# Attention: turned x drained by one scalar copy, its parts made on GpSimd, rows in order 0, 1, 2, 3

### What does this kernel compute?

```python
def _L0_attn_ref(hidden_states, w_q, w_kv, w_proj, b_proj):   # 16 heads of 32, one k and one v head for all
    q = hidden_states @ w_q.T
    k, v = jnp.split(hidden_states @ w_kv.T, 2, axis=-1)
    q = q.reshape(B, S, N_HEADS, HEAD_DIM).transpose(0, 2, 1, 3)
    q = apply_rotary(q * scale_w, pos, xscale)
    k = apply_rotary(k * scale_w, pos, 1.0 / xscale)
    attn = jnp.einsum('bnih,bjh->bnij', q, k)
    attn = jnp.where(causal, -jnp.finfo(attn.dtype).max, attn)
    attn = jax.nn.softmax(attn, axis=-1)
    out = jnp.einsum('bnij,bjd->bind', attn, v)
    return out.reshape(B, S, N_HEADS * HEAD_DIM) @ w_proj.T + b_proj

x = x + 0.5 * _L0_ffn_ref(_layernorm(x), w_gate, w_up, w_down)
x = x + _L0_attn_ref(_layernorm(x), w_q, w_kv, w_proj, b_proj)
x = x + 0.5 * _L0_ffn_ref(_layernorm(x), w_gate, w_up, w_down)
```

### What was edited?

A turned x tile of batches 2 to 7 is copied by ScalarE to a new buffer, xt_raw, with one place; its PSUM bank counts as free when that copy is done, and GpSimd makes xnt_h and xnt_l from the buffer one after the other. The rows of a group come in the order 0, 1, 2, 3. The q and output projections move from steps 1, 3, 5, 7, 9, 11, 13, 15 to 1, 2, 5, 6, 9, 10, 13, 14, the rotations with them; q is turned one tile in each of the steps 10 to 13 instead of two in 10 and 12; GpSimd adds the bias in step 1 instead of 11; and ScalarE drains kv before the last exponentials of step 0 instead of at the start of step 1.

```diff
--- before.py
+++ after.py
@@ -116,6 +116,7 @@
     qrot = place("qrot", [P, TT, D], F32)
     qraw = place("qraw", [P, 2, D], F32)
     qtmp = place("qtmp", [P, D], F32)
+    xt_raw = place("xt_raw", [P, KD, P], F32)
     qt = place("qt", [P, NHG, S], F32)
     causal = place("causal", [P, S], F32)
     probs = place("probs", [P, 3, HG, S], F32)
@@ -153,6 +154,7 @@
         rstd_step = sem("rstd_step")
         xn_done = sem("xn_done")
         xn_turned = sem("xn_turned")
+        xt_copied = sem("xt_copied")
         xnt_h_done = sem("xnt_h_done")
         xnt_done = sem("xnt_done")
 
@@ -654,13 +656,13 @@
             SLOTS = 4
             x4 = x_sb[:, :, :, :].rearrange("p a (b t) d -> p (a b) t d", t=TT)
             AHEAD = 3
-            ORDER = (3, 0, 2, 1)
+            ORDER = (0, 1, 2, 3)
             ON_VECTOR = ((), (1,), (1,), (1, 3))
-            TURN_X, TURN_KV, TURN_K, TURN_Q = {11: 0, 12: 1, 13: 2, 14: 3}, 1, 4, {10: (0, 1), 12: (2, 3)}
-            PROJECT = {0: ("kv", 0), 1: ("q", 0), 3: ("q", 1), 5: ("q", 2), 7: ("q", 3),
-                       9: ("out", 0), 11: ("out", 1), 13: ("out", 2), 15: ("out", 3)}
+            TURN_X, TURN_KV, TURN_K, TURN_Q = {11: 0, 12: 1, 13: 2, 14: 3}, 1, 4, {10: 0, 11: 1, 12: 2, 13: 3}
+            PROJECT = {0: ("kv", 0), 1: ("q", 0), 2: ("q", 1), 5: ("q", 2), 6: ("q", 3),
+                       9: ("out", 0), 10: ("out", 1), 13: ("out", 2), 14: ("out", 3)}
             STATS = {3: 0, 5: 1, 7: 2, 8: 3}
-            ROTATE = {2: 0, 4: 1, 6: 2, 8: 3}
+            ROTATE = {2: 0, 3: 1, 6: 2, 7: 3}
 
             def row_of(K):
                 return ORDER[K % TT]
@@ -739,8 +741,8 @@
                         next_turn("kvt", nxt)
                     if k == TURN_K:
                         next_turn("k", nxt)
-                    for hg in TURN_Q.get(k, ()):
-                        next_turn("qt", nxt, hg)
+                    if k in TURN_Q:
+                        next_turn("qt", nxt, TURN_Q[k])
 
             with nc.Block() as blk:
                 @blk.sync
@@ -815,6 +817,14 @@
                         g.wait_ge(att_h_done, G + 1)
                         g.tensor_tensor(l_of[:, G % NHG], att[:, :], h_of[:, G % NHG].bitcast(F32), ALU.subtract).then_inc(att_l_done, 1)
 
+                    def part_x(B, t):
+                        tok = slice(t * P, (t + 1) * P)
+                        g.wait_ge(xt_copied, (B - 2) * TT + t + 1)
+                        g.tensor_copy(xnt_h[:, 0, :, tok], xt_raw[:, :, :]).then_inc(xnt_h_done, 1)
+                        g.wait_ge(xnt_h_done, (B + m0) * TT + t + 1)
+                        g.tensor_tensor(xnt_l[:, 0, :, tok], xt_raw[:, :, :], xnt_h[:, 0, :, tok].bitcast(F32), ALU.subtract
+                                        ).then_inc(xnt_done, 1)
+
                     def step(K):
                         B, k = divmod(K, UNITS)
                         nxt = B + 1
@@ -825,9 +835,11 @@
                         if nxt < BATCHES:
                             if k in ROTATE:
                                 rotate_q(nxt, ROTATE[k])
-                            if k == 11:
+                            if k == 1:
                                 for t in range(TT):
                                     add_bias(nxt, t)
+                        if nxt + 1 < BATCHES and k - 1 in TURN_X:
+                            part_x(nxt + 1, TURN_X[k - 1])
                         if k == 9 and nxt + 1 < BATCHES:
                             ln_gpsimd(g, nxt + 1 + m0, 0)
 
@@ -861,7 +873,10 @@
                         return bank_of[key]
 
                     def turn_x(B, t):
-                        ps = take_turn(("x", B, t), xnt_done, (B + m0) * TT + t + 1)
+                        if B < 2:
+                            ps = take_turn(("x", B, t), xnt_done, (B + m0) * TT + t + 1)
+                        else:
+                            ps = take_turn(("x", B, t), xt_copied, (B - 2) * TT + t + 1)
                         ln_turn(pe, B + m0, t, ps)
 
                     def project_kv(B):
@@ -1004,8 +1019,8 @@
                         if K + AHEAD < ALL:
                             scores(K + AHEAD)
                         if nxt < BATCHES:
-                            for hg in TURN_Q.get(k, ()):
-                                turn_q(nxt, hg)
+                            if k in TURN_Q:
+                                turn_q(nxt, TURN_Q[k])
 
                     for t in range(TT):
                         turn_x(0, t)
@@ -1052,6 +1067,11 @@
                     def hi_x(B, t):
                         ln_hi(a, B + m0, 0, t, bank_of["x", B, t])
 
+                    def copy_x(B, t):
+                        a.wait_ge(xn_turned, (B + m0) * TT + t + 3)
+                        a.wait_ge(xnt_done, (B + m0) * TT + t)
+                        a.copy(xt_raw[:, :, :], bank_of["x", B, t][:, :].rearrange("p (k n) -> p k n", k=KD)).then_inc(xt_copied, 1)
+
                     def exps(K, s):
                         if K >= ALL:
                             return
@@ -1080,17 +1100,15 @@
                         nxt = B + 1
                         mine = [j for j in range(row_of(K) + 1) if by_scalar(row_of(K), j)]
                         if nxt < BATCHES:
-                            if k == TURN_KV:
-                                drain_kv(nxt)
                             if k == TURN_KV + 1:
                                 drain_kvtok(nxt)
                             if k == TURN_K + 1:
                                 drain_k(nxt)
                         if nxt + 1 < BATCHES and k - 1 in TURN_X:
-                            hi_x(nxt + 1, TURN_X[k - 1])
+                            copy_x(nxt + 1, TURN_X[k - 1])
                         if nxt < BATCHES:
-                            for hg in TURN_Q.get(k - 1, ()):
-                                drain_q(nxt, hg)
+                            if k - 1 in TURN_Q:
+                                drain_q(nxt, TURN_Q[k - 1])
                         if k % TT == 0 and K > 0:
                             drain_sums(K // TT - 1)
                         exps(K + 1, 2)
@@ -1098,6 +1116,8 @@
                         exps(K + 1, 3)
                         if 2 in mine:
                             copy_turned(K, 2)
+                        if k == TURN_KV - 1 and nxt < BATCHES:
+                            drain_kv(nxt)
                         exps(K + 2, 0)
                         exps(K + 2, 1)
 
@@ -1219,8 +1239,6 @@
                         if 1 in ON_VECTOR[i]:
                             copy_turned(K, 1)
                         mask_scores(K + AHEAD - 1, (2, 3))
-                        if nxt + 1 < BATCHES and k - 1 in TURN_X:
-                            lo_x(nxt + 1, TURN_X[k - 1])
                         if nxt < BATCHES and k == TURN_KV + 1:
                             keys(nxt)
                         drain_projection(B, k)
```

### Where does the old version spend its time?

One profiled execution on the slowest core, in us unless ns is written; L12 is line 12 of the kernel. 1 busy time (PEld: TensorE's weight loads), 2 busy tenths in 40 slices (PEclk: granted clock), 3 DMA queues, 4 the chain that ended last, 5 costly groups with the idle time before them and its releaser, 6 DMA issues. The chain is left out here.

```text
span 2945.0 us, 41970 instructions
## 1 busy us (share of the span) xinstructions
PE 2774.5 (94%) x15648; PEld 2219.8 (75%) x15648; DVE 1855.7 (63%) x3511; ACT 1144.5 (39%) x2432; POOL 271.1 (9%) x299
## 2 busy tenths in 40 slices
PE   7999999999999977888888899799999999999998
PEld 6888888888888865566655666688888888888887
DVE  5667567766765555656555656566765676576665
ACT  3233323333333324666555667232333233333331
POOL 0000000000000002344322441000000000000000
PEclk9999999999999998999999999899999999999999
DMA  3211211222031020000000000322031112112100
GB/s 128 87 43 58 86 43 43 80 75 68 22 115 43 15 81 28 1 12 26 26 26 30 12 12 23 115 87 70 18 126 44 43 59 87 51 47 100 44 14 29
DMA packets 65023, 156.13 MB, mean 53 GB/s; under 512 B 6864, under 2 KB 6992, under 8 KB 64592
## 3 DMA queue, kind: packets, MB, share of 16 engines
q1 hardware_dynamic: 64848, 153.77, 15.6%
HBM read 128.58 MB, written 25.17 MB: 52 GB/s over the span
## 5 line engine op out<-in xcount | busy, mean ns | idle before, releaser
L348 PE MATMUL bank<-xnt_h,wgu_h 128*128 128x512 f32 x2048 | 803.9, 393 | 10.2 <-issue 7.4
L348 PE MATMUL bank<-xnt_h,wgu_l 128*128 128x512 f32 x2048 | 799.6, 390 | 0.0
L348 PE MATMUL bank<-xnt_l,wgu_h 128*128 128x512 f32 x2048 | 799.2, 390 | 0.0
L505 DVE TENSOR_TENSOR h<-bank,sg 128x512 f32<-128x512 f32 x256 | 176.9, 691 | 600.0 <-PE bank L348 585.5
L348 PEld LDWEIGHTS bank<-xnt_h,wgu_h 128*128 128x128 f32 x2048 | 385.8, 188 | 90.6 <-issue 8.3
L348 PEld LDWEIGHTS bank<-xnt_h,wgu_l 128*128 128x128 f32 x2048 | 385.4, 188 | 80.7
L348 PEld LDWEIGHTS bank<-xnt_l,wgu_h 128*128 128x128 f32 x2048 | 385.9, 188 | 78.7
L444 ACT ACTIVATE mag<-h 128x512 f32<-128x512 f32 x256 | 162.0, 633 | 702.6 <-DVE h L505 702.6
L367 PE MATMUL bank<-wd_h,hs_h 128*128 128x512 f32 x1024 | 400.7, 391 | 9.1 <-DVE hs_l L540 9.1
L367 PE MATMUL bank<-wd_h,hs_l 128*128 128x512 f32 x1024 | 399.9, 391 | 0.0
L367 PE MATMUL bank<-wd_l,hs_h 128*128 128x512 f32 x1024 | 399.9, 391 | 0.0
(11 more groups left out here) (111 smaller groups left out, 3153.9 us busy)
## 6 DMA issues: line engine op xcount, KB each, us to landing
raw_gu<-in_w_gu SPq DMA_DIRECT2D x128, 512.0 KB, 4.8
raw_d<-in_w_d SPq DMA_DIRECT2D x128, 256.0 KB, 2.6
x_mid<-x_sb SPq DMA_DIRECT2D x64, 256.0 KB, 2.0
x_sb<-in_x SPq DMA_DIRECT2D x32, 256.0 KB, 4.6
x_sb<-x_mid SPq DMA_DIRECT2D x8, 1024.0 KB, 6.0
x_sb<-x_mid SPq DMA_DIRECT2D x32, 256.0 KB, 4.5
out<-x_sb SPq DMA_DIRECT2D x32, 256.0 KB, 2.1
probs<-in_w_q SPq DMA_DIRECT2D x1, 1024.0 KB, 5.5
```

Source lines behind the costliest of these rows:

```text
L348: last = pe.matmul(ps, w[:, r, kind, k], xs[:, b, k], start=(i == 0), stop=(i == 3 * KD - 1))
L505: v.tensor_tensor(h[:, r], bank[UP + r % 2][:, :], sg[:, r % 2], ALU.mult).then_inc(h_done, 1)
```

### What were the times without the change?

| | |
|---|---|
| time before, median of 3 runs (lowest to highest) | 2944.04 us (2939.98 to 2944.64) |
| the profiled execution, its time and its span | 2946.8 us, 2945.0 us |
| busy over the span: TensorE, VectorE, ScalarE, GpSimd | 94%, 63%, 39%, 9% |
| attention, 1300 to 1600 us: TensorE, VectorE, ScalarE, GpSimd busy | 85%, 58%, 60%, 33% |
| granted TensorE clock in that stretch | 0.94 to 0.95 |
| one tile of 128x512: ScalarE xnt_h, VectorE xnt_l | 0.58 us, 0.69 us |
| the same pair for the attention output on GpSimd | 0.68 us, 1.29 us |

### What was predicted before the run?

The prediction took TensorE to set the pace in the attention phase, each of its waits lengthening it. Gains of 30 + 7 + 30 us less 32 us made 35 us, so 2909 us, with a range of 2878 to 2936 us.

### Did it help?

New time over old: 0.9725, so faster.

The changed kernel takes 2862.55 us (median of 4 runs, 2861.93 to 2863.35) against 2944.34 us before (4 runs too, one more than in the table above): 81.8 us less, a ratio of 0.9725 (95% interval 0.9708 to 0.9742). The predicted range ended at 2878 us; the gain is more than twice the 35 us of the sum.

The account below looks back on a forecast made before the run.

Parts of the forecast that it names:

- the sum: Attention phase: 30 us from x, 7 from kv and 30 from masks, less 32 given back, makes 35 us gained.
- waits given back in row 0's step: Row 0's step, short on TensorE, must wait for row 2's mask: 1 us in each of 32 groups, 32 us back.
- mask waits for row 3's mask: Ahead of row 0's scores: a projection now covers the mask of row 3; of 38.4 us, 30 count as gone.
- The x waits: TensorE waits for VectorE to cut x's lower part from the PSUM bank: 30 of 43.4 us counted as gained.
- The doubt: ScalarE's copy of a turned x tile still queues behind exponentials, so only 30 of 43.4 us count as gained.
- The kv drain: TensorE waits 9.5 us for ScalarE to drain kv; draining a step earlier should give 7 us.
- the engine that makes room: GpSimd, idle two thirds of the attention phase, takes the x parts: about 2.0 us a pair against 1.27 us before.
- The strongest way to the other side: Row 0's step: ScalarE and VectorE fall 3 us behind in 32 groups, 96 us, about 2973 us; slower: 0.08.

### Why the gain was foreseen and its size was not

The direction was right, and so was the reading of what TensorE waits for. The size was wrong: 81.8 us were measured where the sum gave 35.

**The main cause.** The change has two halves of nearly the same worth. Freeing the PSUM bank of a turned x tile early, alone, took the kernel from 2944 to 2907.7 us, 37 us. Putting the old row order and the old projection steps back into the changed kernel took it from 2862.6 to 2908.6 us, 46 us. Of these the rows alone are 36 us (2873.1 us with the new rows and the old projection steps) and the projection steps 10 us. That 37 and 46 us make up the whole follows from the way these runs are chained, each from the one before; it does not show that the parts are independent. With the bank freed by an earlier cut on VectorE in place of the copy, the same order was worth 40.6 us (2907.1 to 2866.5 us).

**The step that failed: waits given back in row 0's step.** The prediction took 30 us off the mask waits for row 3's mask, which a projection now covers, and gave 32 us back, 1 us in each of 32 groups, since row 0's step has no projection and TensorE would wait there for row 2's mask. The first half held: the waits ahead of row 0's scores fell from 33.8 to 7.6 us, 26.2 us. The second was far too large: ahead of row 3's scores the waits grew from 2.1 to 5.9 us, 3.8 us in place of 32. In a middle batch one group of four waits, that of step 8, for 0.52 us. The others have other work in that step: step 0 holds the kv projection, step 4 turns k, and ahead of the scores of step 12 stand a turned q and a turned x tile and the 1.26 us for rt. The last batch has none of these pieces, and there all four groups wait, at 1691.44, 1705.63, 1721.22 and 1738.77 us, for 0.52 or 0.53 us each. Two lines of that batch show this wait and one that is left for the mask of row 3:

```profile
1691.44 1.14 PE L945 MATMUL bank<-kt,qt 32*128 32x512 f32 x8 [0.52 <-DVE nmax L1200]
...
1695.93 0.50 PE L945 MATMUL bank<-kt,qt 32*128 32x128 f32 x8 [1.97 <-DVE nmax L1200]
```

So the term had two faults: the wait is half as long as the 1 us assumed, and the pieces that come once in a batch, which stood in the code of the kernel before, were left out. All mask waits of the attention fell from 38.4 to 16.6 us, a gain of 21.8 us where the sum had a loss of 2.

**The x waits** were put at 43.4 us, of which 30 were counted as gained. The trace after shows 1.9 us of waiting for the scalar copy in place of 44.5 us (three groups), 42.6 us gained. The doubt was that the copy would queue behind exponentials, and this is not what delayed it. In the old order, with only the x part changed, TensorE did wait 9.5 us for the copy, in one place, the output projection of step 15, which takes the bank of the x tile turned in step 14. But in the batch read there ScalarE was through with its exponentials and stood 2.03 us until GpSimd had made the parts of the tile before, as xt_raw has one place. The new projection steps removed just that wait of TensorE, since no product takes that bank so soon. The x part alone also uncovered mask waits, 43.1 us against 38.4.

**The kv drain** was counted with 7 of its 9.5 us. The whole wait went, but the turns of q, now one in each step, brought 7.5 us of waiting for rt, which ScalarE copies behind x and q. In the old order the two cancelled: the changed kernel with rows 3, 0, 2, 1 took 2908.6 us, with the x part alone it took 2907.7 us.

**What the sum had not at all: the clock.** It counted waits only. TensorE's busy time in the attention fell by 15.8 us, 666.05 to 650.25 us, for the same matmuls. The trace of the kernel before shows how, in one middle batch (window, length, busy us, granted clock):

```profile
1496.00:1500.00 4.00, 2.60 (x26) 1.00 0.17 66
1500.00:1504.00 4.00, 2.92 (x24) 0.85 0.02 4
1504.00:1506.00 2.00, 0.26 (x2) 0.50 0.02 4
1506.00:1510.00 4.00, 3.94 (x10) 0.54 0.00 0
1510.00:1519.65 9.65, 9.01 (x92) 1.00 0.38 136
```

From 1496 to 1506 TensorE was busy for 2.60, 2.92 and 0.26 us of 4, 4 and 2, around the waits of 2.48 and 1.80 us for x. The granted clock fell to 0.85 and 0.50 and stood at 0.54 in the following 4 us of solid work, a projection that ran at near the lower of the two levels (1.2 GHz of 2.4 GHz). The Trainium skill, TensorE: Matmul & The Clock Gate, section What's actually happening, says that the clock is set by how busy TensorE has been recently; this trace agrees. In the changed kernel the batch shows 1.00 as its mean. Before, all six batches that turn x had 0.95 or 0.96; after, five of the six have 1.00. With only VectorE's cut moved ahead of two masks the attention's busy time was 652.5 us, and with the x part alone 659.5 us, so the waits removed in that place gave back busy time beside their own length, though not always the same share of it.

**The account.** To the prediction's 35 us the traces add 23.8 us from the mask waits, 12.6 us from x and 15.8 us from the clock, and take off 5.0 us for kv against rt, which makes 82.2 us. The two profiled executions differ by 84.6 us in the attention (the medians of all runs by 81.8), so 2.4 us stay outside this account.

**GpSimd.** The prediction let it in as the engine that makes room. Its busy time fits (the parts took 0.61 + 1.28 us), but it has no share in the gain: with the scalar copy kept and both parts made from it by ScalarE and VectorE the kernel took 2857.3 us, 5.3 us less than the changed kernel. It was even waited for: in the changed kernel ScalarE stood 6.8 us in all until GpSimd had emptied xt_raw for the last tile of a batch. GpSimd began on the tile before it late, at 1452.71 us in one batch for a tile copied by 1447.11, as ahead of it in GpSimd's queue stood a copy of the row sums' reciprocals, which waited for VectorE until 1452.16. What counts is when the bank is released. With only VectorE's cut moved ahead of the second pair of masks the kernel before took 2907.1 us, as fast as with the copy and GpSimd. The Trainium skill, PSUM — Partial Sum Buffer, section Engine vs sequencer instructions, says that the queues of ScalarE, VectorE and GpSimd are strictly first in, first out. The trace agrees: the tile's upper part was done at 1496.78 us, and VectorE began the cut at 1500.34, behind four masks and the copy of a turned block.

**The strongest way to the other side** put 3 us in each of 32 groups onto row 0's step, 96 us. In the four row 0 steps of a middle batch TensorE waited 0.52 us (step 8, for a mask) and 1.26 us (step 12, for rt), 1.8 us where that way had 12. In the last batch, which projects nothing in steps 1, 2, 5 and 6, the new order does leave two waits of 1.97 us for the mask of row 3, and the last two batches, in which no x is turned, gained only 1.6 us: 155.2 us before, 153.6 us after, from the first matmul of the last kv projection to the last matmul. Nearly the whole gain, 81.5 of 84.6 us, lies in the six batches that turn x and project beside it.

Left open: whether the row order would gain as much on a kernel in which x never held a bank, since the order with the x cut in its old place can't run; and what rt copied ahead of x would give, 1.25 us a batch by the trace, which was not tried. Nor was a second place in xt_raw, which might spare the old order the wait for GpSimd in step 15.

### What carries over to other kernels?

Where several products take a few PSUM banks in rotation, count for each turn which product takes the same bank next and what stands in its reader's queue ahead of the read; moving the read ahead of two of the masks was worth as much here, 37 us, as a new buffer and a third engine. A buffer of one place only moves the question: its release then hangs on the queue of the engine that empties it. When an order of steps is judged, list all work of each step, the pieces that come once in a batch too, before a wait is charged to every round. And where short waits cluster on TensorE, look at the granted clock behind them: removing them may give back busy time as well.

### What did the runs show of the hardware that was not expected?

The granted clock fell to half in a stretch where no single wait of TensorE was longer than 2.48 us (1496 to 1506 us in the kernel before, busy 5.78 of 10 us). With the x part alone it was 0.50 from 1480 to 1485 us, behind waits of 0.85 and 1.89 us (busy 3.05 of the 5 us from 1475 to 1480). The same waits did not always have that effect. With the old rows put back into the changed kernel two batches in a row with the same waits had a granted clock of 1.00 and 0.98 and took 84.59 and 85.98 us, with TensorE busy for 76.72 and 78.11 us. So the same program paid clock for the same waits in one batch and not in the other.
